# Attention scores of two steps in a row beside the quantized projections, and two more maxima by VectorE transposes

## The edit

In the first 512 steps, TensorE issues scores on even steps only, for two steps at a time, after both of the two exponentials before; then it does the product and pieces of the even step, then those of the odd step. ScalarE's copies of jobs move so that those of two steps follow one another between an odd exponential and the next even one. The maximum over partitions for the bound is taken by a 32x32 transpose on VectorE instead of a trip through DRAM and back, and the scale of `xn` by the helper that other scales already use. The bound's transfer is queued after three job stores and not after eight, and the load of head pair 1 is queued later. The copies of the first two jobs go ahead of one `square`.

```diff
@@ TensorE, attention
-            pe.wait_ge(S_("exp_done"), g + 1)
-            if g + 2 < NG:
-                pair_ready(g + 2)
-                scores(g + 2)
+            ahead = (g + 2, g + 3) if g < NST and g % 2 == 0 else () if g < NST else (g + 2,)
+            if ahead:
+                pe.wait_ge(S_("exp_done"), ahead[-1] - 1)
+            for h in ahead:
+                if h < NG:
+                    pair_ready(h)
+                    scores(h)
@@ ScalarE, attention
+                if g % 2 == 0:
+                    for i in jobs_of.get(g - 3, ()):
+                        job_copy(i)
                 act.activation(pt[j % 4], (P0, P1)[j % 2], AF.Exp, ...
-                for i in jobs_of.get(g - 2, ()):
-                    job_copy(i)
+                if g % 2 == 1:
+                    for i in jobs_of.get(g - 3, ()):
+                        job_copy(i)
@@ ScalarE, start of the jobs
-        square(NU - 2)
         job_copy(0)
         job_copy(1)
+        square(NU - 2)
@@ VectorE, bound (after the last norm_red)
-        dve.tensor_add(nkq[0:16, 14:15], nkq[0:16, 12:13], nkq[0:16, 13:14]) \
+        dve.tensor_add(rdx[0:16, 0:1], nkq[0:16, 12:13], nkq[0:16, 13:14]) \
             ._wait_ge(S_("bound_dve"), 2).then_inc(S_("bound_dve"), 1)
+        dve.transpose(rdt[0:32, :], rdx[0:32, :])._wait_ge(S_("bound_dve"), 3) \
+            .then_inc(S_("bound_dve"), 1)
+        (tensor_max and tensor_scalar on scal, which stood after the eighth gu_max)
@@ SP, bound
-        sp.wait_ge(S_("bound_dve"), 3)
-        sp.dma_start(red_scr[8:9, 0:16], nkq[0:16, 14:15]).then_inc(S_("bsum_out"), 16)
-        store_gu(0)
-        store_gu(1)
-        sp.wait_ge(S_("bsum_out"), 16)
-        sp.dma_start(scal[0:1, 32:48], red_scr[8:9, 0:16]).then_inc(S_("bsum_in"), 16)
-        for n in range(2, 8):
+        for n in range(3):
             store_gu(n)
-        sp.wait_ge(S_("bound_dve"), 5)
+        sp.wait_ge(S_("bound_dve"), 6)
         sp.dma_start(red_scr[9:10, 0:8], scal[0:1, 56:64]).then_inc(S_("bound_out"), 16)
-        store_gu(8)
+        store_gu(3)
+        store_gu(4)
         sp.wait_ge(S_("bound_out"), 16)
         sp.dma_start(scbc[:, 8:16], red_scr[9:10, 0:8].broadcast_to((128, 8)), ...
-        load_pair(1)
-        for n in range(9, 4 * NUG):
+        for n in range(5, 4 * NUG):
+            if n == 28:
+                load_pair(1)
@@ POOL and VectorE, scale of xn
-        reduce_and_spread(pool, "xs", stat[:, 6 * NT:6 * NT + 1], 1, 4, 2, 2, scbc[:, 0:2])
+        max_and_spread(pool, "xs", 1, 4)
```

More of the change, by code:

```diff
@@ L130, in build_core @@
     sFx = sb("sFx", [128, 128], F32)
-    mrow = sb("mrow", [1, 256], F32)
+    xsb = sb("xsb", [128, 2], BF16)
     srow = [sb(f"srow{i}", [128, 8], F32) for i in range(2)]
@@ L259, in build_core @@
     step_of_T = {q: job_step.get(job_no["T", q], -1) for q in range(NQ_W)}
[L262 to L275, removed]
     def max_and_spread(eng, name, n, row):
@@ L952, in dve_program, with col_max @@
         values_out(NT - 1)
-        dve.tensor_reduce(stat[:, 6 * NT:6 * NT + 1].unsqueeze(2), stat[:, 3 * NT:4 * NT].unsqueeze(1),
-                          AX.X, ALU.max)._wait_ge(S_("xn_absmax"), NT).then_inc(S_("xs_final"), 1)
+        def col_max(name, dst, src, sem, n):
+            dve.tensor_reduce(dst, src, AX.X, ALU.max)._wait_ge(S_(sem), n).then_inc(S_(name + "_col"), 1)
+            dve.transpose(rdt, rdx)._wait_ge(S_(name + "_col"), 1).then_inc(S_(name + "_col"), 1)
+            dve.tensor_reduce(rmx.unsqueeze(2), rdt.unsqueeze(1), AX.X, ALU.max) \
+                ._wait_ge(S_(name + "_col"), 2).then_inc(S_(name + "_final"), 1)
+        col_max("xs", rdx[:, 0:1].unsqueeze(2), stat[:, 3 * NT:4 * NT].unsqueeze(1), "xn_absmax", NT)
         def rope_cos(u):
@@ L988, in xs_scale @@
         def xs_scale():
[L989 to L992, removed]
+            dve.wait_ge(S_("xs_spread"), 16)
+            dve.tensor_reduce(scbc[:, 1:2].unsqueeze(2), mbc[:, 0:4].unsqueeze(1), AX.X, ALU.max) \
+                .then_inc(S_("xs_dve"), 1)
+            dve.tensor_scalar(scbc[:, 1:2], scbc[:, 1:2], 1.0 / QMAXI, 1e-12, ALU.mult, ALU.max) \
                 ._wait_ge(S_("xs_dve"), 1).then_inc(S_("xs_dve"), 1)
-            dve.tensor_copy(xqb[0:1, 0:1], scal[0:1, 1:2])._wait_ge(S_("xs_dve"), 2) \
+            dve.tensor_copy(xsb[:, 0:1], scbc[:, 1:2])._wait_ge(S_("xs_dve"), 2) \
                 .then_inc(S_("xs_dve"), 1)
-            dve.tensor_copy(scal[0:1, 2:3], xqb[0:1, 0:1])._wait_ge(S_("xs_dve"), 3) \
+            dve.tensor_copy(scbc[:, 0:1], xsb[:, 0:1])._wait_ge(S_("xs_dve"), 3) \
                 .then_inc(S_("xs_dve"), 1)
-            dve.reciprocal(scal[0:1, 3:4], scal[0:1, 2:3])._wait_ge(S_("xs_dve"), 4) \
-                .then_inc(S_("xs_scale"), 1)
+            dve.reciprocal(scbc[:, 1:2], scbc[:, 0:1])._wait_ge(S_("xs_dve"), 4) \
+                .then_inc(S_("xs_dve"), 1)
         def xq_a(m):
@@ L1003, in xq_a @@
             if m == 0:
-                dve.wait_ge(S_("xs_spread"), 16)
+                dve.wait_ge(S_("xs_dve"), 5)
             else:
@@ L1083, in dve_program @@
             .then_inc(S_("bound_dve"), 1)
-        dve.tensor_add(nkq[0:16, 14:15], nkq[0:16, 12:13], nkq[0:16, 13:14]) \
+        dve.tensor_add(rdx[0:16, 0:1], nkq[0:16, 12:13], nkq[0:16, 13:14]) \
             ._wait_ge(S_("bound_dve"), 2).then_inc(S_("bound_dve"), 1)
+        dve.transpose(rdt[0:32, :], rdx[0:32, :])._wait_ge(S_("bound_dve"), 3) \
+            .then_inc(S_("bound_dve"), 1)
+        s2 = rdt[0:1, 0:16].rearrange("o (h two) -> o h two", two=2)
+        dve.tensor_max(scal[0:1, 48:56], s2[:, :, 0:1].squeeze(2), s2[:, :, 1:2].squeeze(2)) \
+            ._wait_ge(S_("bound_dve"), 4).then_inc(S_("bound_dve"), 1)
+        dve.tensor_scalar(scal[0:1, 56:64], scal[0:1, 48:56], -0.502 / 8.0, -0.01,
+                          ALU.mult, ALU.add)._wait_ge(S_("bound_dve"), 5) \
+            .then_inc(S_("bound_dve"), 1)
         def gu_max(n):
@@ L1101, in dve_program @@
                 q += 1
[L1102 to L1109, removed]
         def norm_rcp(ci):
@@ L1137, in dve_program @@
                 out_copy(ci)
[L1139 to L1143, removed]
         def scale_of(name, n, sc, inv):
```

## The program it belongs to

```python
xn = _layernorm(x)                            # x: 4 batches x 4096 tokens x 1024
s = attention(xn)                             # 16 heads of 64, RoPE, softmax, output projection
q = act_qdq(xn)                               # round(x / scale) * scale, scale = max|x| / 32767
up = act_qdq(q @ lpbq_dequant(w_up).T)        # 4-bit blocks of 32; 3072 columns
gate = act_qdq(q @ lpbq_dequant(w_gate).T)
gate = act_qdq(gate * fixed_qdq_u16(sigmoid(gate)))
o = act_qdq(gate * up)
g = silu(o @ lpbq_dequant(w_down).T)
x = x + s * g
```

## Where the time went without the edit

| what | value |
|---|---|
| time, median of 3 | 1987.83 us (1984.7 to 1988.5) |
| profiled execution, its own time | 1990.18 us |
| its span on the slowest core | 1989.1 us |
| spans of the eight cores | 1969.0 to 1989.1 us |
| TensorE busy | 1826.1 us (92%) |
| ScalarE busy | 1506.8 us (76%) |
| VectorE busy | 1216.1 us (61%) |
| TensorE / ScalarE busy from 600 to 800 us | 197.04 / 179.81 us |
| TensorE / ScalarE busy from 1500 to 1700 us | 182.61 / 200.00 us |
| copy of an `A` job to `eb`, mean | 597 ns |

### Its profile

One profiled execution on the slowest core, in us unless ns is written; L12 is line 12 of the kernel. 1 busy time (PEld: TensorE's weight loads), 2 busy tenths in 40 slices (PEclk: granted clock), 3 DMA queues, 4 the chain that ended last, 5 costly groups with the idle time before them and its releaser, 6 DMA issues.

```text
span 1989.1 us, 27898 instructions; the slowest of 8 cores (1969.0 to 1989.1 us)
## 1 busy us (share of the span) xinstructions
PE 1826.1 (92%) x8691; PEld 659.2 (33%) x8864; DVE 1216.1 (61%) x1633; ACT 1506.8 (76%) x1661; POOL 236.8 (12%) x320
## 2 busy tenths in 40 slices
PE   6998999889999999999999997777799999999998
PEld 3443333333333333333333332111122222234443
DVE  5773786545555454555555445888867588656643
ACT  6753455478998989999899989999999999940000
POOL 0000000001111111111111111112112122210000
PEclk9998999899999999999999999999999999999999
DMA  6864455643335343533353326778889999676531
GB/s 189 213 174 100 139 140 157 189 164 113 116 107 172 109 122 107 171 121 106 117 176 112 107 70 214 238 228 233 267 277 294 310 316 296 206 198 210 167 114 69
DMA packets 165747, 344.56 MB, mean 173 GB/s; under 512 B 53732, under 2 KB 66020, under 8 KB 163556
## 3 DMA queue, kind: packets, MB, share of 16 engines
q1 hardware_dynamic: 146660, 287.95, 46.7%
q0 software_dynamic: 18944, 54.81, 10.4%
HBM read 195.62 MB, written 134.35 MB: 166 GB/s over the span
## 4 chain that ended last, share of the span: by engine, by line
PE 63%; ACT 28%; DMA 4%; issue 2%; DVE 2%; SPq 0%; POOL 0%; DVEq 0%; ACTq 0%; POOLq 0%
ACT pt L850 24%; PE P L649 16%; PE P L724 8%; PE P L666 8%; PE P L702 8%; PE P L607 7%; PE P L704 6%; PE P L585 4%; ACT gtmp L858 3%; PE P L741 3%; PE P L642 1%; PE P L620 1%; DMA ks<-kb 1%; DMA gin<-gate_scr 1%; DMA wvT<-wqkvT 1%
## 5 line engine op out<-in xcount | busy, mean ns | idle before, releaser
L850 ACT ACTIVATE pt<-P,scbc 128x1024 bf16<-128x1024 f32 x1024 | 1091.8, 1257 | 50.9 <-PE P L668 48.5
L666 PE MATMUL P<-ktq 64*128 64x512 bf16 x1024 | 389.4, 380 | 93.2 <-ACT pt L850 58.8
L649 PE MATMUL P<-x_q,wT 128*128 128x512 bf16 x1487 | 409.3, 382 | 11.0 <-ACT eb L828 7.3
L704 PE MATMUL P<-pt,vpair 128*128 128x512 bf16 x1024 | 389.1, 380 | 12.7 <-issue 10.3
L668 PE MATMUL P<-ktq 64*128 64x512 bf16 x1024 | 396.5, 387 | 0.0
L702 PE MATMUL P<-pt,vpair 128*128 128x512 bf16 x952 | 371.4, 390 | 1.9 <-DVE ev L1121 1.4
L1090 DVE TENSOR_REDUCE amx<-eb 128x1 f32<-128x512 f32 x192 | 130.1, 682 | 347.6 <-ACT eb L828 347.5
L666 PEld LDWEIGHTS P<-ktq 64*128 64x128 bf16 x1024 | 94.6, 92 | 535.8 <-issue 531.5
L649 PEld LDWEIGHTS P<-x_q,wT 128*128 128x128 bf16 x1536 | 148.6, 99 | 186.9 <-issue 23.3
L607 PE MATMUL P<-xnT,wqkT 128*128 128x512 bf16 x751 | 175.8, 385 | 2.8 <-DVE vst L908 1.5
L702 PEld LDWEIGHTS P<-pt,vpair 128*128 128x128 bf16 x1024 | 97.9, 96 | 236.8 <-issue 236.5
(11 more groups left out here) (109 smaller groups left out, 1814.9 us busy)
## 6 DMA issues: line engine op xcount, KB each, us to landing
up_scr<-eb SPq DMA_DIRECT2D x96, 256.0 KB, 3.2
gate_scr<-eb SPq DMA_DIRECT2D x96, 256.0 KB, 3.0
gin<-gate_scr SPq DMA_DIRECT2D x48, 512.0 KB, 5.5
t_scr<-gout SPq DMA_DIRECT2D x48, 512.0 KB, 3.9
gin<-t_scr SPq DMA_DIRECT2D x48, 512.0 KB, 10.6
gout<-up_scr SPq DMA_DIRECT2D x48, 512.0 KB, 11.6
t_scr<-gtmp SPq DMA_DIRECT2D x48, 512.0 KB, 8.7
gst<-t_scr SPq DMA_DIRECT2D x96, 256.0 KB, 4.8
```

The source lines that it names most:

```text
L649: m = pe.matmul(bank, wT[k % 3][:, c, :], x_q[:, c, a * 512:(a + 1) * 512], start=(c == 0), stop=(c == ND - 1))
L666: pe.matmul(sc[:, 0:QB], b[0:64, j * 128:(j + 1) * 128], b[0:64, q0:q0 + QB], start=True, stop=True, tile_position=(0, 0))
L704: m = pe.matmul(acc[:, QB:2 * QB], vb[:, j, 64:192], pt[j % 4][:, QB:2 * QB], start=(j == 0), stop=(j == NK - 1))
L850: act.activation(pt[j % 4], (P0, P1)[j % 2], AF.Exp, bias=scbc[:, 8 + pp:9 + pp], scale=0.125)._wait_ge(S_("score_pe"), g + 1) \
```

## Forecast, written ahead of the run

The prediction took TensorE to set the pace beside the jobs: 50 us off its path, 35 us set against it, 15 to 20 us left, 5 us from the start. Sum: 1988 - 17 - 5 = 1966 us, range 1942 to 1988.

## Timing with the edit

Run time stayed within half a per cent, down by 0.4%.

| | before | changed |
|---|---|---|
| undisturbed executions, us | 1984.7 to 1988.5 | 1977.22, 1978.07 |
| ratio, 95% interval | 1 | 0.996 (0.9941 to 0.9979) |
| spans of the eight cores, us | 1969.0 to 1989.1 | 1963.6 to 1977.0 |

The account below looks back on a forecast made before the run.

Parts of the forecast that it names:

- TensorE sets the pace beside the jobs, and each trip from scores to products and back costs 0.2 us: Steps beside the jobs: one round trip fewer in two steps, 3.05 to 2.85 us, about 50 us over 256 pairs.
- ScalarE gives 35 us of this back: Steps beside the jobs: delayed exponentials and copies cost 0.6 to 0.9 us in about 45 of 256 pairs; 35 us set against the gain.
- a single copy of 0.6 us fits into the hole of 0.45 us: ScalarE between two pairs of steps: no scores ready for about 0.45 us; one 0.6 us copy fits there.
- the start gives 5 us: Start of attention: the bound comes before the jobs are done, removing TensorE's 4.92 us wait; about 5 us.
- the later stages keep their lengths: Stages after the jobs: exponentials, then the down projection, set their lengths, so no change.
- The way to the other side: Every pair loses ScalarE's whole 0.45 us hole besides copies: 3.1 to 3.15 us, about 2000 us total; chance of slower 0.12.

Follow-up runs that it names:

- the new start alone: Changed kernel with the pairing of scores and the move of the copies undone, against the kernel before: ratio 0.9977 (0.9963 to 0.9991), 4 to 5 us less.

## Afterwards

### Why the prediction was right in kind and wrong in size

The forecast was 1966 us, 22 us less; the kernel takes about 1978 us, 8 less by the ratio. The gain that was forecast has two parts, 17 us from issuing scores for two steps at a time (a pair of steps) and 5 us from the new start. Measured, the steps beside the jobs gave 6 us and the start 2 to 3 us.

The main cause of the small gain (an A job is a projection in four quarters, a transpose job is one piece; ScalarE copies the result of each out of PSUM): pairing took 57 us off TensorE in the steps beside the jobs, and 51 us came back through ScalarE's copies of job results, which now all stand between two exponentials and the next two. The largest share, 33 of the 51 us, comes from where a transpose job lies in its pair of steps. With the same work laid so that each transpose comes first in its pair, the steps took 757.9 instead of 777.6 us, and the kernel 1955 to 1957 instead of about 1978. Not all 33 us came out of it: the 58 pairs that then began with a transpose still took 3.03 us.

- *That TensorE sets the pace beside the jobs, and each trip from scores to products and back costs 0.2 us.* Right. Pairs in which nothing waits take 2.80 us instead of 3.02. The forecast put 50 us on it, the pairs add up to 57.
- *That ScalarE gives 35 us of this back.* This is the step that failed, by its size: it was 51 us. The forecast saw both ways, the transpose's copy of 1.02 us that follows another copy, and a job that waits for a delayed copy. It priced them together, at 0.6 to 0.9 us for some 45 pairs. The trace has 18 pairs of three quarters of A jobs behind a pair that ended with a transpose, longer by 0.67 us each (12 us), but also 21 pairs with a transpose between two quarters of A jobs, longer by 1.0 us each (21 us). In these TensorE itself waits for the copy of an A job that can't start before two exponentials have run. In 13 of these 21 the transpose's copy was cut to an eighth in one run, and they still took 3.81 us, so it is not the long copy that makes them slow; the same cut brought the pairs behind a transpose from 3.48 to 2.81 us.
- *That a single copy of 0.6 us fits into the hole of 0.45 us that ScalarE has while scores run.* Not quite, and not counted: when an A job ends with its pair, ScalarE first waits 0.5 to 0.6 us for the job's last matmul, and the exponentials start about 0.3 us late. That gave back most of 11 us in the 155 pairs that have no transpose in or right before them, and 5 us in the 21 pairs that begin with a transpose, each of which follows a pair that ends an A job. With the copies cut to 64 columns these 155 pairs took 2.81 instead of 2.87 us, and those 21 took 2.83 instead of 3.05.
- *That the start gives 5 us, since TensorE had waited 4.92 us for the first exponential, and this for the bound.* The bound lands in time now, but the reading was wrong: 2.10 of the 4.92 us were the wait for the bound, on one core of eight, and the rest a table load of 1.28 us and the exponential, which stay. The pairing adds 1.0 us, the second exponential, on every core, and 3.85 us of the wait remain. What the start still gained, 2.5 us by the stretches and 4 to 5 us by the times with the new start alone, lies ahead of the first scores, where the forecast had put nothing; which edit did it stays open.
- *That the later stages keep their lengths.* Right: the stage after the jobs took 566.3 us before and 566.5 us after, the tail the same 228.4 us.
- *The way to the other side, all pairs at 3.1 to 3.15 us because the whole hole is lost in each.* It did not come: the 155 pairs without a transpose took 2.87 us.

The prediction took an average: so many long copies, so much each. The loss depends on the order of pieces within a pair, which could be counted from the listing before the run: among the pairs of three pieces, 21 have the transpose between two quarters, 20 have it last and 21 have it first.

### What to carry to other kernels

When two engines hand buffers to each other and the work is put in larger groups to save a fixed cost, the slack between them shrinks; in this kernel from one step to none. Everything else in the second engine's queue then has a place where it is free and places where it stops the loop. Before grouping, go through each kind of group by the order of its pieces and ask whose buffer the next piece needs and behind what the release stands. Here moving one kind of piece to the front of its group was worth over three times what the grouping had brought, 20 us against 6; without the grouping it was worth nothing (783.8 us in either order).

And before a wait on the profiled core is priced, look at the same place on the others: here one core of eight showed it.

### What the runs showed of the hardware

- A change of TensorE between two 64-row tiles and the whole 128 rows costs about 0.1 us each way: products start 0.31 to 0.32 us behind scores where like matmuls follow at 0.22, and a pair of steps with one round trip less is shorter by 0.22 us (3.02 to 2.80). The Trainium skill, TensorEngine Tiling (Array Packing), Key Properties, says that changing the tiling mode, not just the tile, drains TensorE; the trace agrees, with that price. What makes up the 0.1 us was not separated: the first weight load behind a change starts only with its matmul (904.05 and 904.06 us in the changed kernel) and itself takes 0.09 us. The granted clock was 1.00 from 440 to 1160 us in both kernels.
- ScalarE's copy of 64 columns of fp32 from PSUM took 0.22 to 0.23 us and that of 512 columns 0.60 us; 1024 columns in bf16 took 1.02 to 1.04 and 128 columns 0.28. So a copy cut to an eighth still took over a quarter of its time, and over a third where it had been 0.60 us.
- Taking a maximum over 16 partitions by a transpose on VectorE, instead of through DRAM, together with an earlier place in the queue, brought the issue of the bound's last transfer from 1.9 to 4.0 us ahead of the first scores to 10.5 to 15.4 us ahead (eight cores each).
